# Routed down projections from split operands in a two-layer, eight-core kernel

**Trace summary.** The page is one execution under the profiler, slowest core; times in us unless marked ns, Lnnn a source line. Parts: engine busy times, 40 slices in busy tenths (PEclk is TensorE's granted clock), DMA queues, the critical chain, the costliest instruction groups (busy, mean ns, idle before and its releaser), DMA issues. The chain is left out here.

```text
span 224.3 us, 3950 instructions; the slowest of 8 cores (221.3 to 224.3 us)
## 1 busy us (share of the span) xinstructions
PE 199.5 (89%) x1184; PEld 147.7 (66%) x1184; DVE 163.0 (73%) x448; ACT 143.2 (64%) x431; POOL 121.7 (54%) x151
## 2 busy tenths in 40 slices
PE   7497999967999899999998759959999899999990
PEld 6163768956899798999786528828778444555450
DVE  2376769899999999999899356366991254478925
ACT  3256799968989798999866557254899543322200
POOL 7253144698967998686653364171699421130302
PEclk9766999999999999999999996995899999999999
DMA  5999803200230013100000140000000008997011
GB/s 81 301 313 346 313 6 90 53 0 1 62 83 4 0 31 89 25 0 3 1 0 3 20 123 0 3 0 1 0 0 0 0 12 181 213 218 140 0 47 48
DMA packets 8741, 15.77 MB, mean 70 GB/s; under 512 B 1707, under 2 KB 5520, under 8 KB 7984
## 3 DMA queue, kind: packets, MB, share of 16 engines
q1 hardware_dynamic: 8322, 15.41, 26.3%
q10 hardware_dynamic: 398, 0.12, 0.3%
HBM read 12.58 MB, written 0.59 MB: 59 GB/s over the span
## 5 line engine op out<-in xcount | busy, mean ns | idle before, releaser
L1256 POOL TENSOR_TENSOR relu_sq<-relu 128x512 f32<-128x512 f32 x23 | 24.2, 1075 | 27.4 <-ACT relu L1206 27.4
L1206 ACT ACTIVATE relu<-bank 128x512 f32<-128x512 f32 x36 | 20.7, 596 | 19.5 <-PE bank L1103 19.1
L1125 PE MATMUL bank<-hid,dn 128*128 128x512 f32 x64 | 30.2, 593 | 0.0
L1363 DVE TENSOR_TENSOR hid<-bank,relu_sq 128x512 f32<-128x512 f32 x16 | 10.9, 691 | 18.4 <-PE bank L1120 18.4
L380 PE MATMUL bank<-squares,k_sq 128*128 128x128 f32 x128 | 18.1, 284 | 5.5 <-DVE k_sq L638 5.4
L496 ACT ACTIVATE x_tok<-bank,rstd 128x128 f32<-128x128 f32 x64 | 18.1, 365 | 4.6 <-issue 4.0
L133 POOL TENSOR_TENSOR norm_rstd<-norm_var_eps,norm_power 128x4 f32<-128x4 f32 x16 | 19.0, 1185 | 2.0
L380 PEld LDWEIGHTS bank<-squares,k_sq 128*128 128x128 f32 x128 | 15.5, 191 | 6.7 <-DVE k_sq L638 6.6
L760 POOL TENSOR_TENSOR diff<-x_ch_sb 128x512 f32<-128x512 f32 x16 | 19.2, 1200 | 1.2 <-ACT x_ch_sb L502 1.2
L148 ACT ACTIVATE x_tok<-z,norm_rstd 128x128 f32<-128x128 f32 x56 | 17.9, 403 | 3.0 <-POOL norm_rstd L133 3.0
L1101 PE MATMUL bank<-x_hi,up_hi 128*128 128x512 f32 x36 | 19.0, 527 | 0.0
(11 more groups left out here) (216 smaller groups left out, 492.9 us busy)
## 6 DMA issues: line engine op xcount, KB each, us to landing
weights_wide<-combine_rows SPq DMA_DIRECT2D x8, 512.0 KB, 14.2
x_ch<-in_xT SPq DMA_DIRECT2D x3, 1024.0 KB, 14.1
h_stacked<-h_hi SPq DMA_DIRECT2D x24, 64.0 KB, 2.0
up_raw<-in_up SPq DMA_DIRECT2D x1, 1152.0 KB, 17.1
dn<-in_dn SPq DMA_DIRECT2D x1, 1152.0 KB, 19.8
x_ch<-in_xT SPq DMA_DIRECT2D x2, 512.0 KB, 7.4
h_stacked<-h_lo SPq DMA_DIRECT2D x12, 64.0 KB, 2.0
expert_select_raw<-in_select SPq DMA_DIRECT2D x1, 768.0 KB, 5.4
```

The source lines that it names most:

```text
L1125: e.matmul(O[c][:, :], m["dn"][:, j, :], src[:, :], start=(g % NB == 0), stop=(g in (NB - 1, NB2 - SB - 1)), skip_group_check=True).then_i ...
L1206: e.activation(r[g % NR][:, :], U[g % 3][:, :], ACT.Relu).then_inc(s_r, 1)
L1256: e.tensor_tensor(h2[g % NH][:, :], r[g % NR][:, :], r[g % NR][:, :], ALU.mult).then_inc(s_h2, 1)
```

**Old kernel.**

| | before |
|---|---|
| time, median of 3 runs | 227.6 us (227.19 to 227.99) |
| the profiled execution's own time | 226.27 us |
| its span, slowest core | 224.3 us |
| spans of the 8 cores | 221.3 to 224.3 us |
| PE busy, whole span | 199.5 us (89%) |
| DVE, ACT, POOL busy | 163.0, 143.2, 121.7 us |

**Computes.**

```python
topk_idx, topk_w = _router(x, gate_w, e_bias)        # 6 of 32 experts per token
combine = jnp.zeros((T, N_EXPERTS), topk_w.dtype).at[jnp.arange(T)[:, None], topk_idx].add(topk_w)
h = _relu2(jnp.einsum('th,eih->tei', x, up_w))       # square of relu
h = h * combine[:, :, None]
moe_out = jnp.einsum('tei,ehi->th', h, down_w)
shared = _relu2(x @ shared_up_w.T) @ shared_down_w.T
return (moe_out + shared).reshape(B, S, H)
```

**Modification.**

1. Of every four routed down blocks the first three take three fp32r passes: high weights by high activations, low weights by high activations, high weights by low activations. The high part of the product `hid` is a converting copy on ACT, the low part a subtraction on POOL, in rings of four. The weights' parts are made before, in four pieces each, on ACT and POOL. `down` trails by four steps instead of three.
2. The squares of blocks 24 to 35 are all on ACT (before: 5 of those 12, the rest on POOL).
3. The select matrix comes as bf16 by a DMA that converts, issued by POOL in the first layer; before, it was loaded as float32 at the start of the second layer and cast on POOL.
4. The rings `r` and `h` and the last outputs lie in buffers that are no longer used (x2, tokens, raw up weights, square weights, `h2`).

```diff
+THREES = 3
+        for n in ("dn_hi", "dn_lo"):
+            m[n] = sb(n, [P, THREES * (NRB // 4), P], F32R)
+        m["sel"] = sb("expert_select", [3 * NE, NRB, P], BF16)
...
+def in_threes(j):
+
+    return j < NRB and j % 4 < THREES
...
             e.tensor_copy(m["identb"][:, :], sq("ident")).then_inc(ident_cast, 1)
+            e.dma_start(m["sel"][:, :, :], t["select"]).then_inc(sel_in, 16)
...
-        LEAD, LAG = 24, 3
+        LEAD, LAG = 24, 4
...
-        r, h = ([sb(f"{n}{k}", [P, CH]) for k in range(NR)] for n in ("relu", "hid"))
+        flat = lambda ap: ap.rearrange("p a b -> p (a b)")
+        r = [m["x2T"][:, c * CH:(c + 1) * CH] for c in range(OCH)] + [
+            flat(m["tok"][:, :, :])[:, c * CH:(c + 1) * CH] for c in range(OCH)] + [sb("relu", [P, CH])[:, :]]
+        h = [flat(m["up_raw"][:, TT * k:TT * (k + 1), :]) for k in (1, 2, 3)] + [
+            flat(m["sq"][:, a:a + TT, :]) for a in (SQ["Wd"], SQ["Wq"])]
...
+        NS = 4
+        hh, hl = ([sb(f"{n}{k}", [P, CH], F32R) for k in range(NS)] for n in ("hid_hi", "hid_lo"))
...
-        square_on_act = lambda g: g % 3 == 1 if g < LEAD else g % 5 in (0, 2)
+        square_on_act = lambda g: g >= LEAD or g % 3 == 1
...
+        split = lambda g: in_threes(BLOCKS[g][1])
+        splits = [g for g in range(NB2) if split(g)]
+
+        def ring_free(eng, g):
+
+            if splits.index(g) >= NS:
+                eng.wait_ge(d_mm, splits[splits.index(g) - NS] + 1)
...
             def down(g):
                 c, j = BLOCKS[g]
+                first, last = g % NB == 0, g in (NB - 1, NB2 - SB - 1)
+                if split(g):
+                    n, w = splits.index(g), THREES * (j // 4) + j % 4
+                    if n == 0:
+                        e.wait_ge(dn_lo, NRB // 4)
+                    e.wait_ge(s_hh, n + 1)
+                    e.matmul(O[c][:, :], m["dn_hi"][:, w, :], hh[n % NS][:, :], start=first, stop=False, skip_group_check=True)
+                    e.matmul(O[c][:, :], m["dn_lo"][:, w, :], hh[n % NS][:, :], start=False, stop=False, skip_group_check=True)
+                    e.wait_ge(s_hl, n + 1)
+                    e.matmul(O[c][:, :], m["dn_hi"][:, w, :], hl[n % NS][:, :], start=False, stop=last,
+                             skip_group_check=True).then_inc(d_mm, 1)
+                    return
                 src = hidden(e, g)
...
+            def down_high(j):
+                e.activation(m["dn_hi"][:, THREES * j:THREES * (j + 1), :], m["dn"][:, 4 * j:4 * j + THREES, :],
+                             ACT.Copy).then_inc(dn_hi, 1)
...
+                if 1 <= g <= NB2 and split(g - 1):
+                    src = hidden(e, g - 1)
+                    ring_free(e, g - 1)
+                    e.activation(hh[splits.index(g - 1) % NS][:, :], src, ACT.Copy).then_inc(s_hh, 1)
...
+            def down_low(j):
+                e.wait_ge(dn_hi, j + 1)
+                e.tensor_tensor(m["dn_lo"][:, THREES * j:THREES * (j + 1), :], m["dn"][:, 4 * j:4 * j + THREES, :],
+                                m["dn_hi"][:, THREES * j:THREES * (j + 1), :].bitcast(F32), ALU.subtract).then_inc(dn_lo, 1)
...
+            for j in range(2):
+                down_low(j)
             for n in range(NHALF):
                 c, _, ts = half(n)
                 e.wait_ge(s_ve, n + 1)
                 e.tensor_tensor(rstd[c][:, ts], ve[c][:, ts], power[:, 0:HT], ALU.pow).then_inc(s_rstd, 1)
-            e.wait_ge(sel_in, 16)
-            e.tensor_copy(sel[:, :, :], wide[:, :, :]).then_inc(sel_cast, 1)
+            for j in range(2, NRB // 4):
+                down_low(j)
...
+                if 1 <= g <= NB2 and split(g - 1):
+                    n = splits.index(g - 1)
+                    e.wait_ge(s_hh, n + 1)
+                    ring_free(e, g - 1)
+                    e.tensor_tensor(hl[n % NS][:, :], hidden(e, g - 1), hh[n % NS][:, :].bitcast(F32),
+                                    ALU.subtract).then_inc(s_hl, 1)
```

More of the change, by code:

```diff
@@ L225, in first_layer @@
             "gram_mm", "x2_turned", "x2_copied", "gram_out"))
-        bp_ready = sem("bp_step")
+        bp_ready, sel_in = sem("bp_step"), sem("select_in")
         raw_mm, late_ready, weights_turned = sem("raw_v_mm"), sem("late_step"), sem("weights_turned")
@@ L797, in _ @@
             ])
+            e.wait_ge(sel_in, 16)
 class Router:
@@ L927, in second_layer @@
         aux = m["aux"]
-        wide, sel = sb("expert_select_raw", [3 * NE, NRB, P]), sb("expert_select", [3 * NE, NRB, P], BF16)
+        sel = m["sel"]
         x3T, xh, xl = each("x3_ch"), each("x3_hi", d=F32R), each("x3_lo", d=F32R)
         NB2, NR = OCH * NB, 5
-        LEAD, LAG = 24, 3
+        LEAD, LAG = 24, 4
         TURN = 4
         NH = LEAD + 3
-        r, h = ([sb(f"{n}{k}", [P, CH]) for k in range(NR)] for n in ("relu", "hid"))
+        flat = lambda ap: ap.rearrange("p a b -> p (a b)")
[3 more added lines that the diff above has]
+            flat(m["sq"][:, a:a + TT, :]) for a in (SQ["Wd"], SQ["Wq"])]
         h2 = [sb(f"relu_sq{k}", [P, CH]) for k in range(NH)]
-        oT = [m["x2T"][:, c * CH:(c + 1) * CH] for c in range(OCH)]
-        x4 = [m["up_raw"][:, TT * c:TT * (c + 1), :] for c in range(OCH)]
+        oT = [h2[k][:, :] for k in (12, 13)]
+        x4 = [tv(h2[k][:, :]) for k in (14, 15)]
+        NS = 4
+        hh, hl = ([sb(f"{n}{k}", [P, CH], F32R) for k in range(NS)] for n in ("hid_hi", "hid_lo"))
         parts4, mv4 = each("norm4_parts", (P, TT, 6)), each("norm4_mv", (P, TT, 2))
@@ L945, in second_layer @@
         by_dma = lambda g: BLOCKS[g][0] == OCH - 1
-        cr = wide[0:NE, 0:CH // P, :].rearrange("p a b -> p (a b)")
+        cr = flat(m["up_raw"][0:NE, 0:TT, :])
         rows_mm, rows_out, rows_in = sem("rows_mm"), sem("rows_copied"), sem("rows_in_dram")
         wide_in = [sem(f"weights_wide_in{n}") for n in range(NRB // GROUP)]
-        sel_in, sel_cast, power_set = sem("select_in"), sem("select_cast"), sem("power3_set")
+        power_set = sem("power3_set")
         sums_mm, raw_mm, dv, pw = sem("bn_sums_mm"), sem("raw_qk_mm"), sem("bn_step"), sem("bn_rstd")
@@ L958, in second_layer @@
             "var3_done", "rstd3_done", "x3_turned", "x3_copied", "x3_hi_done", "x3_lo_done", "logits_mm"))
-        u_mm, c_mm, s_r, s_h2, s_h2a, s_h, d_mm, s_o, o_turned = (sem(n) for n in (
-            "up_mm", "weight_mm", "relu_done", "square_done", "square_act_done", "hid_done", "down_mm", "out_copied",
-            "out_turned"))
+        u_mm, c_mm, s_r, s_h2, s_h2a, s_h, s_hh, s_hl, d_mm, s_o, o_turned = (sem(n) for n in (
+            "up_mm", "weight_mm", "relu_done", "square_done", "square_act_done", "hid_done", "hid_hi_done", "hid_lo_done",
+            "down_mm", "out_copied", "out_turned"))
         s_parts4, s_mv4, s_ve4, s_rstd4, d_half, s_rest, s_nmr4 = (sem(n) for n in (
@@ L971, in second_layer @@
         WW = NB * P // NW
-        w_hi, w_lo = sem("weights_hi"), sem("weights_lo")
+        w_hi, w_lo, dn_hi, dn_lo = (sem(n) for n in ("weights_hi", "weights_lo", "down_weights_hi", "down_weights_lo"))
         cut = lambda n, j: m[n][:, :, :].rearrange("p a b -> p (a b)")[:, j * WW:(j + 1) * WW]
@@ L1010, in hidden @@
             squared(eng, g)
-            return h2[g % NH]
+            return h2[g % NH][:, :]
         def square_free(eng, g):
@@ L1023, in _ @@
         def _(e):
-            e.dma_start(wide[:, :, :], t["select"]).then_inc(sel_in, 16)
             e.wait_ge(rows_out, 1)
@@ L1105, in gather @@
             def gather(c):
-                e.wait_ge(sel_cast, 1)
                 e.wait_ge(R.c_out, c + 1)
@@ L1114, in spread @@
                     i = routed_before(g)
-                    if i == 0:
-                        e.wait_ge(sel_cast, 1)
                     e.wait_ge(R.c_out, g // NB + 1)
@@ L1123, in down @@
                 c, j = BLOCKS[g]
+                first, last = g % NB == 0, g in (NB - 1, NB2 - SB - 1)
[10 more added lines that the diff above has]
+                    return
                 src = hidden(e, g)
-                e.matmul(O[c][:, :], m["dn"][:, j, :], src[:, :], start=(g % NB == 0), stop=(g in (NB - 1, NB2 - SB - 1)),
-                         skip_group_check=True).then_inc(d_mm, 1)
+                e.matmul(O[c][:, :], m["dn"][:, j, :], src, start=first, stop=last, skip_group_check=True).then_inc(d_mm, 1)
             def down_last():
@@ L1186, in _ @@
                 e.activation(mp[c][:, :, :], bq(MP[c][:, 0:BC * P]), ACT.Copy).then_inc(s_mp, 1)
+            for j in range(3):
+                down_high(j)
             e.wait_ge(s_zz, 1)
@@ L1192, in _ @@
                 e.activation(x3k[0][:, k, :], z[0][:, k, :], ACT.Copy, scale=rstd[0][:, k:k + 1]).then_inc(normed3[0], 1)
+            down_high(3)
             for c in range(OCH):
@@ L1205, in relu @@
                     squared(e, g - NR)
-                e.activation(r[g % NR][:, :], U[g % 3][:, :], ACT.Relu).then_inc(s_r, 1)
```

(7 more changed lines are left out.)

**Estimate beforehand.** TensorE's passes were taken to bound the routed down blocks; of 3.8 us saved about 1.0 to 1.5 us would remain, plus 0.4 us at the head, about 1.8 us in sum: 225.8 us, range 223.3 to 228.6 us.

**Outcome.** Change in run time: +2.8%.

| | before | after |
|---|---|---|
| time, median | 227.6 us (3 runs) | 233.82 us (4 runs, 232.74 to 235.68) |
| the profiled execution's own time | 226.27 us | 235.68 us |
| its span, slowest core | 224.3 us (core 6) | 233.9 us (core 0) |
| spans of the 8 cores | 221.3 to 224.3 us | 227.3 to 233.9 us |

The ratio after to before is 1.028, 95% interval 1.018 to 1.038: the change made the kernel slower. (One timed run of before, at 241.5 us, fell into the chip's slow state and is not part of the ratio.) I had forecast 225.8 us.

A forecast was written before the change was run, and what follows sets the result against it.

The forecast's parts named there:

- TensorE's gain: Routed down blocks, second layer: three split passes take 0.70 us against 0.86 plain; 24 x 0.16 = 3.8 us, half per chunk.
- Chunk 0 has room on POOL and ACT: First chunk: added copy and subtraction fit; a block takes TensorE about 1.3 us, one POOL operation 1.04 us.
- The cost of a pair in chunk 1: Second chunk: POOL needs at least 12 x 1.10 us, sharing with DVE perhaps 12 x 1.35 = 16.2 us.
- The sum for chunk 1: From 197.5 us, POOL's work ends at 213.7, one plain block more 214.9, against 215.9 before; 1.0 to 1.5 us remain.
- The way to slower that I named: Second chunk: POOL and DVE exclude each other fully, 12 x 1.67 = 20 us, about 230 us in all; slower 0.20.
- The rest of the change costs nothing: Transfer in layer 1 and reused buffers should cost nothing; late squares fit on ACT.
- The 0.4 us that I expected to gain at the head of the layer: Head of the stage: the select matrix's cast leaves, two POOL subtractions take its place; 0.4 us counted as gain.

**Why the prediction was wrong.**

The main cause: in chunk 1, DVE multiplies two operands that both lie in SBUF, and POOL subtracts from SBUF at the same time; the two engines take turns, one pair in 1.69 us, where TensorE needs a block every 0.74 us. With only the DVE operand moved to PSUM, the kernel went from 233.8 to 227.1 us.

- TensorE's gain: right. I said that three fp32r passes take 0.70 us instead of 0.86 us, so 1.9 us per chunk. With the blocks of chunk 0 alone split, the stage of the down blocks took 40.5 us against 42.3 before and 42.1 with nothing split, and the kernel 225.2 us against 227.5.
- Chunk 0 has room on POOL and ACT: right, though a subtraction takes 1.29 us and not the 1.04 us that I counted there. DVE reads the spread weights from PSUM in that chunk, at 0.69 us beside a busy POOL.
- The cost of a pair in chunk 1: this step failed. I put a POOL subtraction at 1.10 us, the pace of its squares, and the pair with DVE at 1.35 us, for which no row stood. A subtraction takes 1.29 us even alone, and a pair 1.69 us: DVE's product waits out POOL's instruction, then POOL waits out the product. The row for this was there before the change: a product beside one POOL square took 1.30 us instead of 0.63, that is, it waited. The pace of 1.10 us came from a stretch in which DVE ran short router operations of 128x256; it said nothing of a product twice as long.
- The sum for chunk 1: it put the routed blocks' end at 214.9 us. Before the change they ended at 216.4 us on the slowest core (I had taken 215.9), and after it at 225.8 us. Of the 10.9 us between forecast and result, 2.6 us had been brought from ahead of the stage by that core. The first subtraction of chunk 1 began, with this taken off, 1.3 us later than the 197.5 us counted: the last ones of chunk 0 already shared with DVE's first products of chunk 1 (two took 3.16 us, 0.6 more than alone), and for 0.7 us POOL waited for the copy of a product that was late for the same reason. The twelve subtractions and what stood between them took 22.2 us instead of 16.2: about 19.3 us of subtractions, 1.8 us of two square roots in POOL's queue, and 1.3 us in which POOL waited for the next product, as DVE was behind too. The half clock in the last blocks added 1.1 us.
- The way to slower that I named, full exclusion with 12 x 1.67 us and about 230 us in all, had the right mechanism and the right pair, and I gave slower 0.20. That its 1.67 us is so near the measured 1.69 us is partly luck: it added 0.63 and 1.04 us, where the lengths are 0.68 and 1.29 us and some 0.3 us of them overlap. Its sum was also short: 197.5 + 20.0 + 4 x 0.63 is 220.0 us, not 219, and by that about 231 us in all. It lacked the late start, the queued roots and the clock.
- The clock was not in the sum. With TensorE only two thirds busy in chunk 1, its granted clock fell to 1.2 GHz for some us on every core; with no block split, with only chunk 0 split, or with the DVE operand in PSUM it stayed at 2.4 GHz there (granted clock 1.00 on all eight cores). On four cores this came while TensorE waited for POOL anyway and cost nothing; on the other four, the slowest among them, it met the last blocks, where a plain block took 1.71 us instead of 0.86. That is about 1.1 us, and the metric takes the slowest core.
- The rest of the change costs nothing: right within the runs. With no block split and all else kept, the kernel took 227.1 us, 0.998 of before (0.995 to 1.001). The 0.4 us that I expected to gain at the head of the layer was too much: the two DVE operations there took 1.97 us after, against 2.10 us, a gain of 0.1 us.

The Trainium skill, "SBUF — State Buffer", section "Who interferes with whom", states that a DVE instruction with two SBUF inputs contends with a GpSimd instruction that reads SBUF, that the port pair which the two share is an exclusive lock, that issue order decides who blocks, and that with at most one SBUF input there is no contention outside two-port modes. The traces here agree: 0.68 us for the product that starts first, 1.7 us where it comes second, 0.69 us with one operand in PSUM. The same page, section "Terms", has the pair held for the full instruction; by the lengths recorded here not quite, as a pair takes 1.69 us and not 0.68 + 1.29 = 1.97 us.

What stays open: why a subtraction with an fp32r result takes 1.29 us on POOL where a float32 square of the same size takes 1.04; no run separated the type of the result from the second operand.

**What to carry to other kernels.**

Before an idle engine gets new work, look at where the operands of its neighbour lie in the same stretch: POOL reading SBUF beside DVE multiplying two SBUF operands is nearly one engine's time, not two, and is to be summed. Price a stage by each engine and each such pair against the time per block of the engine that bounds it, separately for each part of the loop; here the same edit gained 1.7 to 1.9 us in one chunk and made the other 7.7 to 8.8 us longer. Where one row shows full waiting and another seems to show little, take the row with the same shapes.

**What the runs showed of the hardware.**

- The exclusion is close to total: a product of 0.68 us and a subtraction of 1.29 us, each by its own record when alone, give 1.69 to 1.72 us per pair, three in a row in 5.10 us. Not quite the sum of 1.97 us, so 0.25 to 0.28 us of a pair do overlap. A DVE operation of 128x2 waits as well: 1.23 us beside a subtraction, 0.16 us beside POOL's root.
- The granted clock of a starved TensorE fell to half for a few us on each of the eight cores, in every case once within chunk 1, where TensorE was two thirds busy; on core 0 just as it became the bound again (0.67 from 222 to 224 us, 0.50 from 224 to 226 us). With the operand in PSUM the clock stayed full on all eight cores until the closing matmuls, and the last plain block stood at 0.86 us. Lost overlap on two other engines so cost a second time.
- A DMA of POOL that converts float32 to bf16 (0.39 MB, 12.5 us to landing) runs beside the first loads. Together with the rest of the change, and with nothing split, it left the time at 0.998 of before (0.995 to 1.001); it was not tried alone.
